# A transformer block with two expert layers on one core: gates with tokens on partitions, expert weights spread before they are turned, a second expansion in rounded halves

**Profiler page.** One profiled execution on the slowest core, in us unless ns is written; L12 is line 12 of the kernel. 1 busy time (PEld: TensorE's weight loads), 2 busy tenths in 40 slices (PEclk: granted clock), 3 DMA queues, 4 the chain that ended last, 5 costly groups with the idle time before them and its releaser, 6 DMA issues. The chain is left out here.

```text
span 2523.1 us, 53979 instructions
## 1 busy us (share of the span) xinstructions
PE 2446.1 (97%) x16112; PEld 2170.0 (86%) x16112; DVE 1881.5 (75%) x3286; ACT 1317.1 (52%) x3752; POOL 753.6 (30%) x744
## 2 busy tenths in 40 slices
PE   5999999999989999999999999999999989999999
PEld 4767877778768899999999999999999977777756
DVE  7547999999970678878787888878788866656551
ACT  2224555555542577777777777777777741111120
POOL 0234666666650222222222222222222211312020
PEclk9999999999989999999999999999999999999999
DMA  8622323333335788888889888888889886566502
GB/s 314 238 87 72 114 94 96 96 96 112 96 110 173 234 281 296 305 279 300 295 286 302 286 294 303 282 295 300 282 300 300 280 269 218 198 209 207 167 34 100
DMA packets 434116, 542.42 MB, mean 215 GB/s; under 512 B 36980, under 2 KB 350100, under 8 KB 429460
## 3 DMA queue, kind: packets, MB, share of 16 engines
q1 hardware_dynamic: 391012, 394.37, 46.8%
q0 software_dynamic: 36864, 134.23, 16.3%
q10 hardware_dynamic: 6192, 13.19, 1.5%
HBM read 440.65 MB, written 101.01 MB: 215 GB/s over the span
## 5 line engine op out<-in xcount | busy, mean ns | idle before, releaser
L1198 DVE CUSTOM_DVE_ANT_0 at_sm<-ps,at_mask 128x544 f32<-128x544 f32 x512 | 369.7, 722 | 250.6 <-PE ps L1110 239.6
L1143 PE MATMUL ps<-at_pt,at_v_raw 128*128 128x128 f32 x4096 | 541.1, 275 | 1.2 <-issue 1.2
L1143 PEld LDWEIGHTS ps<-at_pt,at_v_raw 128*128 128x128 f32 x4096 | 497.7, 192 | 1.4 <-issue 1.4
L1241 ACT ACTIVATE at_pt<-ps 128x512 f32<-128x512 f32 x512 | 304.4, 595 | 293.4 <-PE ps L1119 293.3
L885 POOL TENSOR_TENSOR pr_m<-pr_qn,tb 128x256 f32<-128x256 f32 x320 | 331.5, 1056 | 260.6 <-DVE pr_qn L854 245.4
L1254 ACT ACTIVATE at_pr<-at_sm,at_nm 128x544 f32<-128x544 f32 x512 | 383.3, 749 | 15.6 <-DVE at_nm L1198 11.9
L722 PE MATMUL ps<-pr_hi,xh 128*128 (+1 forms) x768 | 319.7, 416 | 8.2 <-DVE pr_qn L854 6.4
L1191 DVE TENSOR_TENSOR at_k_lo<-shared,at_k_hi 128x1088 fp32r<-128x1088 f32 x256 | 325.8, 1273 | 0.0
L1068 POOL DMA_INDIRECT at_v_raw<-v_cache,at_idx x256 | 275.9, 1078 | 113.5 <-issue 62.4
L1119 PE MATMUL ps<-constants,at_pr 128*128 128x128 f32 x2048 | 306.8, 272 | 0.1
L723 PE MATMUL ps<-pr_lo,xh 128*128 (+1 forms) x768 | 304.7, 397 | 0.0
(11 more groups left out here) (230 smaller groups left out, 4438.8 us busy)
## 6 DMA issues: line engine op xcount, KB each, us to landing
shared<-k_t SPq DMA_DIRECT2D x1024, 128.0 KB
qk_t<-pr_stage SPq DMA_DIRECT2D x160, 256.0 KB, 2.3
shared<-qk_t SPq DMA_DIRECT2D x64, 512.0 KB, 7.8
o_t<-at_ot SPq DMA_DIRECT2D x64, 512.0 KB
o_raw<-o_t SPq DMA_DIRECT2D x32, 1024.0 KB, 5.9
shared<-ri_d SPq DMA_DIRECT2D x32, 1024.0 KB, 8.1
f_w<-wqkv SPq DMA_DIRECT2D x12, 1024.0 KB, 5.8
s_k_in<-k_cache SPq DMA_DIRECT2D x16, 512.0 KB, 7.4
```

The costliest lines, as they stand in the source:

```text
L1143: last = e.matmul(ps[:, 5 + w, k * P:(k + 1) * P], v_raw[:, q, c, g * D:(g + 1) * D], pt[:, r, c * P:(c + 1) * P], start=(k == 0 and c == ...
L1198: e.tensor_tensor_reduce(out=halves(sm[:, r, :]), in0=ps[:, 2 * r:2 * r + 2, 0:W], in1=halves(mask[:, q, :]), scale=-SC, scalar=3e38, op0= ...
L1241: e.activation(pt[:, r, :], ps_w, ACT.Copy).then_inc(s_pt, 1)
```

**Old kernel.**

| | us |
|---|---|
| median of three runs (2525.05, 2526.78, 2529.46) | 2526.78 |
| the profiled execution, its own time | 2524.91 |
| its span, first to last instruction | 2523.1 |
| first expert layer, first gate to the end of the last second expansion (98.78 to 196.08) | 97.3 |
| second expert layer, the same (2421.36 to 2517.64) | 96.3 |

**Reference program.**

```
x = x + _L0_ffn_ref(_L0_cond_ref(x, ...), L0 weights)      # state-space layer, then experts
x = x + _L1_ffn_ref(_L1_cond_ref(x, ...), L1 weights)      # paged attention, then experts

def _L1_ffn_ref(x, W_base, b_base, W_router, A_stack, B_stack):   # E=8 experts, R=16; _L0_ffn_ref alike
    logits = xf @ W_router.T                     # [2048, 8]
    probs = jax.nn.softmax(logits, axis=-1)
    topk_p, topk_i = jax.lax.top_k(probs, 2)
    topk_p = topk_p / jnp.sum(topk_p, axis=-1, keepdims=True)
    combine = jnp.sum(jax.nn.one_hot(topk_i, 8) * topk_p[..., None], axis=1)   # [2048, 8]
    h = jnp.einsum('nd,erd->ner', xf, A_stack)   # [2048, 8, 16]
    h = h * combine[..., None]
    lora_out = jnp.einsum('ner,eor->no', h, B_stack) * SCALING
    return xf @ W_base.T + b_base + lora_out     # 512 -> 512
```

**Change tried.** The gates' product is turned round: x is the weights and `g` the moving operand of 8 columns, so that the logits come out with tokens on partitions, with no copy and no transposes. The expert weights are spread to 128 columns (8 experts x 16) on VectorE, as four `route` operations of 512 elements, before TensorE turns them 128x128; `expand` and its matrix go. hw and B get high and low halves, and the second expansion is three rounded products per `ob`. The high half of W moves to ScalarE, its low half to VectorE, the halves of B are GpSimd's. x is halved in another order: block 0, block 1, then the last two blocks by k; the last eight low halves stand behind the first route.

```
-            for i in range(NB):
-                for k in range(KB):
-                    cols = slice(i * 512, (i + 1) * 512)
-                    e.wait_ge(s_xh, i * KB + k + 1)
-                    e.tensor_tensor(x_lo[:, k, cols], act[:, k, cols], x_hi[:, k, cols].bitcast(F32),
-                                    ALU.subtract).then_inc(s_xl, 1)
+            for n in range(KB):
+                low(n)
+            for k in range(KB):
+                e.wait_ge(s_wh, k + 1)
+                e.tensor_tensor(w_lo[:, k, :], w[:, k, :], w_hi[:, k, :].bitcast(F32), ALU.subtract).then_inc(s_wl, 1)
+            for n in range(KB, 2 * KB):
+                low(n)
             e.wait_ge(s_lg, 1)
...
-            v(lambda e: e.tensor_tensor(route[:, :, :], one1[:, :, :], one2[:, :, :], ALU.add))
-            done["route"] = line.n
+            for i in range(NB):
+                t = slice(4 * i, 4 * i + 4)
+                v(lambda e, t=t: e.tensor_tensor(route[:, t, :, :], spread(one1[:, t, :], 3, R), spread(one2[:, t, :], 3, R), ALU.add))
+                done["route", i] = line.n
+                if i == 0:
+                    for n in range(2 * KB, NB * KB):
+                        low(n)
             e.wait_ge(s_in, 16 * 4)
             for i in range(NB):
                 e.wait_ge(s_wx, i + 1)
                 e.wait_ge(s_h, i + 1)
                 e.scalar_tensor_tensor(out=hw, in0=ps[:, 6, :], scalar=scaling, in1=wexp,
                                        op0=ALU.mult, op1=ALU.mult).then_inc(s_hw, 1)
+                e.wait_ge(s_hwh, i + 1)
+                e.tensor_tensor(hw_lo, hw, hw_hi.bitcast(F32), ALU.subtract).then_inc(s_hwl, 1)
...
             if tables:
                 e.wait_ge(s_nw, 32)
-                e.wait_ge(s_v, done["route"])
+                e.wait_ge(s_v, done["route", 0])
                 rope_tables(e, s_tab, tables[0], tables[1], nw, tables[2], tables[3])
...
-            for i in range(NB):
+            for t in range(NT):
                 for k in range(KB):
-                    last = e.matmul(ps[0:E, 4 + i, :], g[:, k, :], act[:, k, i * 512:(i + 1) * 512],
+                    last = e.matmul(ps[:, 0, t * E:(t + 1) * E], act[:, k, t * P:(t + 1) * P], g[:, k, :],
                                     start=(k == 0), stop=(k == KB - 1))
-                last.then_inc(s_lt, 1)
-            e.wait_ge(s_lc, NB)
-            for t in range(NT):
-                last = e.transpose(ps[:, 0, t * E:(t + 1) * E], lgt[:, t * P:(t + 1) * P], cst[0:E, C_ID:C_ID + E])
             last.then_inc(s_lg, 1)
...
+                    if i == 0 and ob == 1:
+                        turn_weights(i)
                 if i == 0:
-                    turn_weights(i)
-                    expand(i)
-                e.wait_ge(s_hw, i + 1)
+                    e.wait_ge(s_bl, 1)
+                e.wait_ge(s_hwl, i + 1)
                 for ob in range(KB):
-                    e.matmul(ps[:, 1 + ob, :], lb[:, ob * P:(ob + 1) * P], hw,
-                             start=False, stop=True).then_inc(s_mm, 1)
+                    rows, out = slice(ob * P, (ob + 1) * P), ps[:, 1 + ob, :]
+                    e.matmul(out, lb_hi[:, rows], hw_hi, start=False, stop=False)
+                    e.matmul(out, lb_lo[:, rows], hw_hi, start=False, stop=False)
+                    e.matmul(out, lb_hi[:, rows], hw_lo, start=False, stop=True).then_inc(s_mm, 1)
```

More of the change, by code:

```diff
@@ L56 @@
 C_IOTA = C_ID + P
-C_EXPAND = C_IOTA + LK
-C_FREQ = C_EXPAND + P
+C_FREQ = C_IOTA + LK
 C_MUL = C_FREQ + D // 2
@@ L71, in constants @@
     c[:, C_IOTA:C_IOTA + LK] = np.arange(LK)
-    for e in range(E):
-        c[e, C_EXPAND + e * R:C_EXPAND + (e + 1) * R] = 1.0
     exponents = np.arange(0, D, 2, dtype=np.float32) / np.float32(D)
@@ L424, in load, with ffn @@
         e.dma_start(self.lb[:, :], dram[lb_n]).then_inc(self.s_in, 16)
-def ffn(nc, block, sems, ps, dram, inputs, tag, act, src, out, scaling, cst, lgt, room, resid, halves=None, tables=None, weights=None):
+def ffn(nc, block, sems, ps, dram, inputs, tag, act, src, out, scaling, cst, room, resid, halves=None, tables=None, weights=None):
     NB = T // 512
@@ L442, in ffn @@
         m1, m2, fm, d, e2, p1, p2 = (sb(n, [P, NT]) for n in ("m1", "m2", "fm", "d", "e2", "p1", "p2"))
[L443 to L447, removed]
+        lb_hi, lb_lo = (sb(n, [E * R, L], F32R) for n in ("lb_hi", "lb_lo"))
+        hw, wexp = room[:, 0:512], room[:, 512:1024]
+        hw_hi, hw_lo = (sb(n, [E * R, 512], F32R)[:, :] for n in ("hw_hi", "hw_lo"))
+        route = room[:, T:2 * T].rearrange("p (t e r) -> p t e r", e=E, r=R)
+        s_xh, s_xl, s_ah, s_al, s_wh, s_wl, s_bh, s_bl, s_lg, s_v, s_e2, s_rt, s_wx, s_h, s_hw, s_hwh, s_hwl, s_mm, s_ev, s_hi, s_lo, s_tab = (
+            sem(n) for n in ("xh", "xl", "ah", "al", "wh", "wl", "bh", "bl", "lg", "v", "e2", "rt", "wx", "h", "hw", "hwh", "hwl", "mm", "ev",
                              "hi", "lo", "tab"))
@@ L452, in ffn @@
         done = {}
+        order = [(i, k) for i in range(2) for k in range(KB)] + [(i, k) for k in range(KB) for i in range(2, NB)]
         if tables:
@@ L468, in _ @@
                 e.wait_ge(s_lg, 1)
-                e.wait_ge(s_xl, NB * KB)
+                e.wait_ge(s_xl, 3 * KB)
             load(0)
@@ L490, in _, with low @@
             v = lambda f: line(f(e))
-            for i in range(NB):
-                for k in range(KB):
-                    cols = slice(i * 512, (i + 1) * 512)
-                    e.wait_ge(s_xh, i * KB + k + 1)
-                    e.tensor_tensor(x_lo[:, k, cols], act[:, k, cols], x_hi[:, k, cols].bitcast(F32),
-                                    ALU.subtract).then_inc(s_xl, 1)
+            def low(n):
+                i, k = order[n]
+                cols = slice(i * 512, (i + 1) * 512)
+                e.wait_ge(s_xh, n + 1)
+                e.tensor_tensor(x_lo[:, k, cols], act[:, k, cols], x_hi[:, k, cols].bitcast(F32),
+                                ALU.subtract).then_inc(s_xl, 1)
+            for n in range(KB):
[5 more added lines that the diff above has]
+                low(n)
             e.wait_ge(s_lg, 1)
@@ L552, in _ @@
                 e.tensor_tensor(a_lo[:, k, :], a[:, k, :], a_hi[:, k, :].bitcast(F32), ALU.subtract).then_inc(s_al, 1)
[L553 to L556, removed]
+            e.tensor_copy(lb_hi[:, :], lb[:, :]).then_inc(s_bh, 1)
+            e.wait_ge(s_bh, 1)
+            e.tensor_tensor(lb_lo[:, :], lb[:, :], lb_hi[:, :].bitcast(F32), ALU.subtract).then_inc(s_bl, 1)
             if tables:
                 e.wait_ge(s_nw, 32)
-                e.wait_ge(s_v, done["route"])
+                e.wait_ge(s_v, done["route", 0])
                 rope_tables(e, s_tab, tables[0], tables[1], nw, tables[2], tables[3])
@@ L563, in _ @@
         def _(e):
-            for i in range(NB):
[L565 to L569, removed]
+            for n, (i, k) in enumerate(order):
+                cols = slice(i * 512, (i + 1) * 512)
+                e.activation(x_hi[:, k, cols], act[:, k, cols], ACT.Copy).then_inc(s_xh, 1)
+                if n == KB - 1:
+                    e.wait_ge(s_in, 16 * 4)
+                    for m in range(KB):
+                        e.activation(w_hi[:, m, :], w[:, m, :], ACT.Copy).then_inc(s_wh, 1)
             e.wait_ge(s_v, done["gap"])
@@ L572, in _ @@
             for i in range(NB):
+                wait(e, s_hw, i)
                 e.wait_ge(s_rt, i + 1)
-                e.activation(route_t[:, i % 2, :], ps[0:E, 7, :], ACT.Copy).then_inc(s_rte, 1)
-                wait(e, s_hw, i)
-                e.wait_ge(s_we, i + 1)
                 e.activation(wexp, ps[:, 5, :], ACT.Copy).then_inc(s_wx, 1)
+                e.wait_ge(s_hw, i + 1)
+                e.activation(hw_hi, hw, ACT.Copy).then_inc(s_hwh, 1)
                 if halves:
@@ L602, in turn_weights @@
             def turn_weights(i):
-                e.wait_ge(s_v, done["route"])
-                wait(e, s_rte, i)
+                e.wait_ge(s_v, done["route", i])
+                wait(e, s_wx, i)
                 for t in range(4):
-                    last = e.transpose(ps[0:E, 7, t * P:(t + 1) * P], route[:, i * 4 + t, :], cst[:, C_ID:C_ID + P])
+                    tile = route[:, i * 4 + t:i * 4 + t + 1, :, :].rearrange("p t e r -> p (t e r)")
+                    last = e.transpose(ps[:, 5, t * P:(t + 1) * P], tile, cst[:, C_ID:C_ID + P])
                 last.then_inc(s_rt, 1)
[L609 to L613, removed]
             for i in range(NB):
@@ L619, in _ @@
                 wait(e, s_hw, i)
-                e.wait_ge(s_xl, (i + 1) * KB)
+                e.wait_ge(s_xl, (i + 1) * KB if i < 2 else NB * KB)
                 for k in range(KB):
@@ L627, in _ @@
                     e.wait_ge(s_wl, KB)
-                if i > 0:
-                    expand(i)
                 for ob in range(KB):
@@ L1441, in build @@
```

(5 more changed lines are left out.)

1 line of the change is left out of this document (removed).

**Outcome.** The edit cost 0.70% of the run time.

The changed kernel takes 2544.8 us (median of eight runs, 2542.34 to 2545.68) where the kernel before takes 2526.5 (2523.10 to 2529.82): a ratio of 1.0070, 95% interval 1.0059 to 1.0081, slower by 18 us. The forecast was 2550. The profiled execution has a span of 2543.7 us, 20.6 more than the earlier trace rows.

A forecast was written before the change was run, and what follows sets the result against it. Each expert layer was taken to last TensorE's list of work plus its waits. The profiled 2524.9 us plus 24.2 (first layer) and 1.4 (second), with clock lost and low halves blocked, gave 2550 us; range 2516 to 2560.

The forecast's parts named there:

- case (3): Both expert layers: clock falls in the gates and GpSimd blocks VectorE's low halves; +24.2 and +1.4, 2550 us, chance 0.48.
- rival (1): Gates: clock holds because loads count as work, low halves still blocked; +12.8 and -11.3, 2526 us, chance 0.35.
- rival (2): VectorE not held up by GpSimd: 2503 us with clock held (chance 0.08), 2528 with it lost (0.07).
- Neither: Rival (2) with the clock held: low halves unblocked, layers -10.7 and -11.3, 2503 us, chance 0.08.
- The queue ahead of hw: First layer, VectorE: eight low halves at 2.85 us, three routes, hw and its halves; about 30.3 us to TensorE's release.
- The full addition: Low halves beside GpSimd: each waits out GpSimd's 2.38 us, then takes 0.62; 3.00 each, release 1.2 us later.
- The clock in the gates: Gates of 8 columns: clock falls some 3 us in, 101 records at half rate, 25.8 us for 14.4, +11.4 a layer.
- The sum: Whole kernel: profiled 2524.9 us plus 24.2 for the first expert layer and 1.4 for the second, 2550.
- the pace of the gates: Gate records: 0.113 us each at full clock, 14.4 us for 128; 0.226 at half rate, 25.8 us in all.
- the release: First layer: first route 6.9 us after the gates, then 30.3 us until TensorE may start the second expansion.
- the half clock behind the wait: First layer, dense work after TensorE's long wait: runs at half rate for a time, 2.2 to 2.9 us on top.
- the spreading product: TensorE, each layer: the product that spreads expert weights goes, 4 x 0.86 = 3.4 us saved.

The follow-up runs named there:

- gates of 512: Changed kernel with the gates of the kernel before put back (16 products of 512 columns, copies, transposes): 2524.6 us, ratio 0.9997 to the kernel before.
- 128 columns: Changed kernel, each gate product moving the 8 columns sixteen times over, same products and weight loads: 2523.4 us, ratio 0.9988 to the kernel before.
- 64 columns: Changed kernel, each gate product moving the 8 columns eight times over, same products and weight loads: 2543.8 us, ratio 1.0054 to the kernel before.
- halved tables: Changed kernel, GpSimd's eight table products of 1024 elements made sixteen of 512: 2536.8 us, ratio 1.0039 to the kernel before.
- tables later: Changed kernel, GpSimd's rotary tables starting after the low half of block 0's hw, not at the first route: 2522.4 us, ratio 0.9985.
- three kernels with both causes removed: Changed kernel with old gates and tables later (2502.6 us), these plus early low halves of x (2497.7), or 128-column gates with both moves (2499.4).

**Why the prediction was right.**

**The mechanism** was the forecast's, case (3), in both halves, and the experiments realized the other cases as well. Blocked and clock lost: forecast 2550, measured 2544.8. Blocked with the clock held, rival (1): 2526, measured 2524.6 and 2523.4. Not blocked with the clock lost, rival (2): 2528, measured 2522.4 and 2522.2. Neither: 2503, measured 2502.6, 2499.4 and 2497.7. No run has the 8-column gates at full clock: where the clock is held, gates of 512 or 128 columns stand in for them. The half of the forecast that rests on the clock came true partly by luck: it had a little under 6 in 10, on two rows that pointed both ways, and with 64 columns the time differed by some 12 us from one execution to the next.

**The queue ahead of hw.** Route to TensorE's release was put at 30.3 us and took 29.95 (129.58 to 159.53). TensorE's wait was put at 22.7 us with the clock held in the gates; with it lost TensorE arrives later as well, and the wait is 19.20; with 128 columns, where the clock held, it is 22.5. The Trainium skill's page "SBUF — State Buffer", section "Who interferes with whom", has such a pair of instructions contend for one shared pair of ports, which it calls an exclusive lock. The runs with whole and with halved tables agree: a low costs 2.8 and 1.69 us. The full addition that I had read out of it (3.00 us a low) does not hold to the tenth: the starts are 2.80 apart. One reading of a row was wrong and did no harm: the subtraction of 4.12 us does not end with its GpSimd operation but 1.2 us before it (147.53 and 148.72 by the earlier trace rows); the sum used the 4 us of the row, and the route in that place took 4.02.

**The clock in the gates.** It was to fall some 3 us in: it fell after 3.06 and after 1.21. Half-rate records were put at 0.226 us each and run at 0.213 (21.44 us for the last 100), so the first layer's gates are 24.50 us and not 25.8. The second's are 26.2, since the clock fell earlier there. The page "TensorE: Matmul & The Clock Gate" of the Trainium skill, section "What's actually happening", ties the clock to how busy the engine has been; read with loads as busy it would have held the clock here. The records show TensorE busy without a gap at 0.50, with 8 columns and in the traced execution with 64.

**The sum** is 4.1 us too high for the first layer (24.2, measured 117.43 less 97.30 = 20.1) and 1.3 for the second (1.4, measured 0.1). In the first 1.3 is the pace of the gates, 0.6 the release (the route came 6.64 us after the gates for 6.9, and the queue took 29.95 for 30.3), 0.5 the half clock behind the wait (1.7 for 2.2). The rest, 1.7 us in each layer (the second's gates took 0.4 more than I had put), lies in the blocks behind the first expansion, where more was saved than the sum has. Part of it is the spreading product: in blocks 1 to 3 of the kernel before it held TensorE for 1.02 to 1.05 us until the next product of W, where I counted 0.86. Another part is that the 60 rounded products of such a block follow each other more closely: in the first layer they take 14.14 us for 14.33. Over three blocks each of the two gives 0.5 to 0.6 us; the remainder I did not separate. The wait in the second layer was added up wrongly (30.3 less 28.5 is 1.8 and not 1.6), which changed nothing: TensorE did not wait for hw there at all (its first expansion, at 2484.92, follows the last product of W directly); the half clock behind the gates gave VectorE the time.

**What was gained and where it went.** The old waits, the spreading and the second expansion are real gains, 11 to 12 us a layer (of the three only the second expansion was run by itself). The second layer gives all of it back in its own gates. The first loses some 9 us there, 3 in the products right behind them, which still run at half clock (122.94 to 128.81), and 21 at the wait with the half clock behind it, and so ends 20.1 longer than before (it is 117.43 us long, 107.64 with gates of 128 columns and 96.47 with the tables later).

**What to carry to other kernels.**

Before work is put on an idle engine, list for each place in its queue which other engine's operations run beside it: VectorE work with two inputs in SBUF that stood beside a run of GpSimd operations cost one GpSimd operation each here (2.8 us for 0.62), and a place without them gave the whole wait back. When a product is turned round so that few columns move behind each weight load, price it at both levels of the clock and look at the granted clock of a stretch, since busy time shows no loss. A change that is slower as a whole can hold a gain: each part run alone tells which to keep.

**What the runs showed that was not expected.**

The step from 64 to 128 columns, with the same loads, is in the traces the difference between a clock of 0.50 and 1.00 for whole gate stretches; the median fell by 20 us although TensorE moved twice as many columns. With 64 columns the executions lay up to 15 us apart, with 8 and with 128 under 4.

GpSimd is slowed as well: its 2.40 us operation lasts 2.8 beside a VectorE operation of 0.62, and the pair, 2.75 to 2.80 from start to start, is shorter than the two after each other (3.02). VectorE operations with one input in PSUM and one in SBUF pass freely: in the run with tables later four L548 took 2.73 us beside L394 and L395, as long as without GpSimd in the changed kernel at 179.41 (2.76).

In the three kernels with both causes removed the second layer's gates begin at a low clock (0.66 over the first 5 us in the stretch above) and take 1.6 to 1.7 us more than in others, after the same 2.8 us without work ahead of them. Why there and not elsewhere stayed open.
